# Attention probabilities as matmul weights, and expert weights loaded in parts, in a gated attention and routed FFN kernel

## The edit

The value product swaps its operands: the probabilities (128 rows by 64 tokens) are the weights and 18 columns of `vblk` (two heads' V and their ones) are streamed. The result has the tokens on the partitions, so VectorE reads it straight from PSUM; ScalarE's copy to `oU` and TensorE's transposes of it are gone. The expert weights are loaded by 16 DMAs, one a step from step 6 on, in place of two. Their turning goes layer by layer rather than by expert; ten of the 16 pieces are turned in the draining steps (ended one step before the tokens are counted) and six behind them, where VectorE, not ScalarE, copies the pieces. The warming matmuls ahead of the FFN are gone, and VectorE takes the same order of work in the draining steps as before them.

```diff
     TB = 8
     COUNTED = NP + 8
-    W_LOOP = 2 * NE - 2
-    WARM = 4
+    W_LOOP = NE + 2
     EB = (NE - 1).bit_length()
     LAST = 10
...
         tokT_ps, qk_ps = b4[:, 0:256], b4[:, 0:256]
-        o_ps = b5[:, 0:256]
         arr_ps = b5[:, :].bitcast(F16).rearrange("p (a g t) -> p a g t", a=2, g=G)
-        pv_ps = b6[:, 0:256].rearrange("p (g b t) -> p g b t", g=2, b=2)
+        o_ps = b6[:, 0:256].rearrange("p (r c) -> p r c", c=32)[:, :, 0:18]
         y_ps, logit_ps, rank_ps = b6[:, 288:416], b6[:, 416:416 + NE], b6[:, 432:432 + NE]
...
         probT = sb("probT", [P, 2, PR, P])
         rden = sb("rden", [P, 2, PR, 2])
-        oU = sb("oU", [P, 2, 2 * P])
         attn = sb("attn", [P, 2, H, D])
         attnT = sb("attnT", [P, 2, P])
...
         def weights_of(n):
-            first = NP + 2
-            steps = NP + LAST - first
-            return range(W_LOOP * (n - first) // steps, W_LOOP * (n + 1 - first) // steps) if n >= first else ()
+            ends = (0, 0, 2, 4, 6, 8, 9, 10, 10, 10)
+            return range(ends[n - NP - 1], ends[n - NP]) if n > NP else ()
         def weights(w):
-            return w % 2, w // 2
+            return w // NE, w % NE
         def lows_of(w):
-            return (w + 1) // 2
+            return max(0, min(w, NE))
         def weight_bank(w):
...
             load_context(4, 0)
             load_context(5, 1)
-            sp.dma_start(w1raw[:, :, :], W1.rearrange("e (c f) d -> f (e c) d", f=P)).then_inc(s("ld_ew"), 16)
-            sp.dma_start(w2raw[:, :, :].rearrange("p (e c) f -> p e (c f)", e=NE),
-                         W2.rearrange("e d f -> d e f")).then_inc(s("ld_ew"), 16)
+            def load_expert(w):
+
+                layer, e = weights(w)
+                dst = (w1raw, w2raw)[layer][:, e * FC:(e + 1) * FC]
+                if layer == 0:
+                    sp.dma_start(dst, W1[e].rearrange("(c f) d -> f c d", f=P)).then_inc(s("ld_ew"), 16)
+                else:
+                    sp.dma_start(dst.rearrange("p c f -> p (c f)"), W2[e]).then_inc(s("ld_ew"), 16)
+
             for p in range(VB, NP):
                 load_bias(p, p % 2)
                 if p + 2 < NP:
                     load_context(p + 2, (p + 2) % VB)
+                if 0 <= p - 6 < 2 * NE:
+                    load_expert(p - 6)
             sp.wait_ge(s("filler_set"), 2)
...
             def step(n, phase):
                 par = phase % 2
-                p = n - 4
-                if live(p):
-                    b = (par - 4) % 2
-
-                    wait(act, "pv_done", p + 1)
-                    wait(act, "o_done", p - 1)
-                    nc.scalar.copy(oU[:, b], b6[:, 0:256]).then_inc(s("oU_set"), 1)
                 p = n - 3
                 if live(p):
...
             run_steps(act, work)
-            for w in range(W_LOOP, 2 * NE):
-                keep_weights(w)
-            act.wait_ge(s("table_set"), 2)
             def halves(turn, buf):
...
                         b = (par - 4) % 2
-                        wait(dve, "o_done", p + 1)
+                        wait(dve, "pv_done", p + 1)
                         wait(dve, "oT_done", p - 1)
-                        o = o_ps.rearrange("p (r c) -> p r c", c=32)[:, :, 0:18].rearrange("p r (h c) -> p r h c", c=9)
+                        o = o_ps.rearrange("p r (h c) -> p r h c", c=9)
                         v.reciprocal(rden[:, b], o[:, :, :, 8]).then_inc(s("rden_set"), 1)
                         wait(dve, "rden_set", p + 1)
...
                         v.tensor_tensor(place2[:, b], rank_ps, onehot[:, b], ALU.mult).then_inc(s("rank_read"), 1)
-                if n < NP:
-                    normalise_and_maximum()
-                    read_sums()
-                else:
-                    read_sums()
-                    normalise_and_maximum()
+                normalise_and_maximum()
+                read_sums()
                 p = n - 5
...
                                     ).then_inc(s("ew_lo"), 1)
+            def keep_weights(w):
+
+                dve.wait_ge(s("ewT_done"), w + 1)
+                layer, e = weights(w)
+                if w == W_LOOP:
+                    dve.wait_ge(s("ew_hi"), W_LOOP)
+                v.tensor_copy(w2T[:, e * F:(e + 1) * F], weight_bank(w)).then_inc(s("ew_hi"), 1)
+
             def work(n, phase):
...
             v.tensor_copy(onehotT16[0:NE, :], b5[0:NE, 0:NT]).then_inc(s("onehotT_set"), 1)
             v.tensor_copy(onehotT16[32:32 + NE, :], b5[0:NE, 0:NT]).then_inc(s("onehotT_set"), 1)
-            split_weights(W_LOOP)
+            keep_weights(W_LOOP)
+            keep_weights(W_LOOP + 1)
             dve.wait_ge(s("b1sel_done"), 1)
             v.tensor_copy(b1sel[:].rearrange("p c k -> p (c k)"), b6[:, 0:FC * NT]).then_inc(s("b1sel_set"), 1)
-            split_weights(W_LOOP + 1)
+            for w in range(W_LOOP + 2, 2 * NE):
+                keep_weights(w)
             def normalise(turn, buf):
...
                 for r in range(g * G, g * G + G):
-                    j = slice(32 * (r % G), 32 * (r % G) + 32)
                     for c in range(2):
-                        last = mm(pv_ps[j, g, c, :], vblk[:, (phase - 3) % VB, r, c, :], probT[:, b, r, c * T:(c + 1) * T],
+                        tok = slice(c * T, c * T + T)
+                        last = mm(o_ps[tok, r, :], probT[:, b, r, tok], vblk[:, (phase - 3) % VB, r, c, 0:18],
                                   start=True, stop=True)
                 return last
...
                     wait(pe, "maxparts_set", p + 1)
                     tr(maxT_ps, maxparts[:, b].rearrange("p a h -> p (a h)"), identb[:]).then_inc(s("maxT_done"), 1)
-                p = n - 4
-                if live(p):
-                    b = (par - 4) % 2
-
-                    wait(pe, "oU_set", p + 1)
-                    wait(pe, "arrT_set", capped(n - 1, NP))
-                    wait(pe, "attn_set", p)
-                    for g in range(2):
-                        last = tr(o_ps[:, g * P:(g + 1) * P], oU[:, b, g * P:(g + 1) * P], ident[:])
-                    last.then_inc(s("o_done"), 1)
-
                 if live(n - 5) or live(n - 7):
...
                     b = (par - 5) % 2
                     wait(pe, "oT_set", p + 1)
-                    wait(pe, "oU_set", capped(n - 3, NP))
+                    wait(pe, "attn_set", capped(n - 3, NP))
                     if p == 0:
                         pe.wait_ge(s("adds_o"), 6)
...
                         pe.wait_ge(s("wrT_set"), 1)
                     wait(pe, "arrT_set", p)
-                    wait(pe, "attn_set", n - 3)
                     for a in range(2):
                         for g in range(G):
...
                         wait(pe, "logit_set", min(n - 7, NP))
                     wait(pe, "rank_read", n - 8)
+                    wait(pe, "attn_set", p)
                     pv(phase, b, 0)
                 p = n - 1
...
                 if w == 0:
-                    pe.wait_ge(s("ld_ew"), 32)
+                    pe.wait_ge(s("ld_ew"), 16 * 2 * NE)
                     pe.wait_ge(s("score_set"), NP)
                 if w == 2:
...
             run_steps(pe, work)
+            turn_weights(W_LOOP)
             pe.wait_ge(s("tile_cols"), 2)
             mm(b7[0:1, 64:64 + P], t_row[:], ident[:], start=True, stop=True)
             pe.wait_ge(s("pack_set"), TB + 1)
             mm(b7[0:1, 64 + P:64 + P + NT // TB], t_we[:], pack[:], start=True, stop=True).then_inc(s("table_done"), 1)
             pe.wait_ge(s("tile_onehot"), 1)
             tr(b5[0:NE, 0:P], tile_onehot[:], ident[:]).then_inc(s("tile_onehotT"), 1)
-            turn_weights(W_LOOP)
+            turn_weights(W_LOOP + 1)
+            turn_weights(W_LOOP + 2)
             pe.wait_ge(s("onehotT_set"), 1)
             for c in range(FC):
                 last = mm(b6[:, c * NT:(c + 1) * NT], b1rows[:, c * P:(c + 1) * P], onehotT[:], start=True, stop=True)
             last.then_inc(s("b1sel_done"), 1)
-            turn_weights(W_LOOP + 1)
+            for w in range(W_LOOP + 3, 2 * NE):
+                turn_weights(w)
             pe.wait_ge(s("table_set"), 2)
             words = [pe.value_load(table_e[0:1, turn:turn + 1], min_val=0, max_val=(1 << TB * EB) - 1)
                      for turn in range(NT // TB)]
-            for _ in range(WARM):
-                mm(b4[:, :], ident[:], w1raw[:, 0:FC, :].rearrange("p c d -> p (c d)"), start=True, stop=True)
             pe.wait_ge(s("b_set"), 3)
             pe.wait_ge(s("onehotT_set"), 3)
```

## The computation

```python
q, k, v = heads(ln(x) @ Wq.T + bq), heads(ctx @ Wk.T + bk), heads(ctx @ Wv.T + bv)
scores = q @ k.T * D ** -0.5 + attn_mask + bias + bias      # bias is (64, 16, 64, 64)
probs = softmax(scores)
out = probs @ v                                             # per head: 64x64 by 64x8
x = x + tanh(g_x) * (out.reshape(B, T, E) @ Wo.T + bo)
xf = ln(x).reshape(-1, 128)
e = argmax(xf @ Wr.T + br)
h = relu(xf @ W1[e].T + b1[e])                              # 128 -> 512
x = x + tanh(g_f) * (h @ W2[e].T + b2[e])                   # 512 -> 128
```

## Where the time went without the edit

| what | before |
|---|---|
| runs, us | 367.02, 371.82, 372.08 (median 371.82) |
| profiled execution, us | 367.92 |
| its span, us | 366.1 |
| TensorE, busy share of the span | 85% (310.1 us) |
| VectorE | 72% (264.3 us) |
| ScalarE | 63% (231.0 us) |
| GpSimd | 57% (210.1 us) |
| mask additions on GpSimd, one a step | 32, 2.36 us each |
| start of the mask additions that follow 35.38 us | 42.06, 55.35, 61.20, 67.67 |
| start of the last ones | 220.23, 227.85 |
| value product on TensorE | 1024 instructions, 28.6 us busy |
| granted TensorE clock, 50 to 55, 55 to 60 us | 0.97, 0.50 |
| granted TensorE clock, 259 to 271 us | 0.50 |
| first FFN tile reaches TensorE | 274.98 |

### One profiled run, no edit

One profiled execution on the slowest core, in us unless ns is written; L12 is line 12 of the kernel. 1 busy time (PEld: TensorE's weight loads), 2 busy tenths in 40 slices (PEclk: granted clock), 3 DMA queues, 4 the chain that ended last, 5 costly groups with the idle time before them and its releaser, 6 DMA issues. The chain is left out here.

```text
span 366.1 us, 13531 instructions
## 1 busy us (share of the span) xinstructions
PE 310.1 (85%) x4507; PEld 261.7 (71%) x4507; DVE 264.3 (72%) x882; ACT 231.0 (63%) x713; POOL 210.1 (57%) x359
## 2 busy tenths in 40 slices
PE   0497758999999999999999997766599999999990
PEld 0375547878878787878878785655457989899980
DVE  3665544878798999999899998648426777777750
ACT  1364655899999999898989986456214443434430
POOL 6425807577777868777787866536201445444442
PEclk9999996999999999999999999699559999999997
DMA  5983996556657475665748562000220222222200
GB/s 115 199 175 70 298 259 105 108 92 112 110 91 129 77 129 95 114 109 95 127 76 136 86 114 36 8 19 25 84 51 19 64 69 57 60 74 60 72 24 0
DMA packets 85810, 34.24 MB, mean 94 GB/s; under 512 B 70088, under 2 KB 81754, under 8 KB 85744
## 3 DMA queue, kind: packets, MB, share of 16 engines
q1 hardware_dynamic: 81600, 28.50, 40.5%
q0 software_dynamic: 2272, 4.33, 4.7%
q10 hardware_dynamic: 1872, 0.54, 0.7%
HBM read 28.41 MB, written 5.41 MB: 92 GB/s over the span
## 5 line engine op out<-in xcount | busy, mean ns | idle before, releaser
L450 POOL TENSOR_TENSOR bias_m<-bias_in,halfmask 128x1024 f32<-128x1024 f32 x32 | 75.5, 2360 | 6.8 <-DMA bias_in<-in_fside_Bx16xSxS_dram 6.8
L474 POOL DMA_INDIRECT out_dram<-ffn_tiles,tile_in x39 | 38.0, 974 | 63.1 <-DVE ffn_tiles L1010 60.6
L1116 PE MATMUL scoreT_ps<-ident,score 128*128 128x128 f32 x256 | 51.4, 294 | 0.5 <-issue 0.4
L1118 PE MATMUL scoreT_ps<-maxT,pick 128*128 128x128 bf16 x256 | 49.1, 229 | 0.0
L779 DVE SCALAR_TENSOR_TENSOR score<-bias_m,score_ps 128x1024 f32<-128x1024 f32 x32 | 39.1, 1220 | 10.1 <-POOL bias_m L450 9.8
L1312 PE MATMUL bank<-w2T,ffn_tiles 128*128 x312 | 45.2, 288 | 0.0
L428 POOL DMA_INDIRECT routed_rows<-row_out,dest x32 | 33.1, 1034 | 18.8 <-issue 17.3
L1116 PEld LDWEIGHTS scoreT_ps<-ident,score 128*128 128x128 f32 x256 | 38.5, 151 | 5.1 <-issue 0.7
L1312 PEld LDWEIGHTS bank<-w2T,ffn_tiles 128*128 128x128 f32 x312 | 37.7, 191 | 2.7
L650 ACT CAST ffn_tiles<-bank 128x128 f16<-128x128 f32 x39 | 10.3, 266 | 45.4 <-PE bank L1286 45.3
L802 DVE TENSOR_REDUCE negmax<-score 128x16 f32<-128x1024 f32 x32 | 38.7, 1209 | 0.1
(11 more groups left out here) (218 smaller groups left out, 924.4 us busy)
## 6 DMA issues: line engine op xcount, KB each, us to landing
bias_in<-in_fside_Bx16xSxS_dram SPq DMA_DIRECT2D x64, 256.0 KB, 4.6
tile_in<-routed_rows SPq DMA_DIRECT2D x39, 68.0 KB, 1.8
ctx_in<-in_ctx_dram SPq DMA_DIRECT2D x32, 64.0 KB, 4.2
w2raw<-in_L_ffn_W_dram SPq DMA_DIRECT2D x1, 2048.0 KB, 16.7
out_dram<-ffn_tiles,tile_in POOLq DMA_INDIRECT x39
routed_rows<-row_out,dest POOLq DMA_INDIRECT x32, 3.8
routed_rows<-filler SPq DMA_DIRECT2D x5, 68.0 KB, 1.8
routed_rows<-filler ACTq DMA_DIRECT2D x4, 68.0 KB, 1.7
```

The lines of the kernel that those rows point to most:

```text
L450: nc.gpsimd.tensor_tensor(bias_m[:, b], bias_in[:, b], halfmask[:, :].rearrange("p (a s) -> p a s", a=1).to_broadcast([P, H, T]), ALU.add) ...
L474: nc.gpsimd.indirect_dma_start(out=out_rows, out_offset=bass.IndirectOffsetOnAxis(ap=tile_in[:, buf, W_ID:W_ID + 1].bitcast(U32), axis=0), ...
L1116: mm(o, score[:, b, 2 * r:2 * r + 2, :].rearrange("p h s -> p (h s)"), ident[:], is_transpose=True, start=True, stop=False, skip_group_che ...
L1118: last = mm(o, pick[:, r, :], maxT[:, b], start=False, stop=True, skip_group_check=True)
```

## Expected

The prediction took two chains as tight in the attention loop: VectorE with GpSimd, about 6.36 us a step, and nearly full TensorE. Terms 1 - 8 - 6 - 2 = -15 us, from 367 to 372 us, gave 355 us, range 347 to 366.

## On the chip

Run time went down by 3.6%.

The changed kernel takes 356.44 us (median of 4 runs, 353.44 to 358.74) against 369.83 us (4 runs, 367.02 to 372.08) for the kernel before: a ratio of 0.964, 95% interval 0.952 to 0.975. The profiled executions have spans of 355.7 and 366.1 us.

The account below looks back on a forecast made before the run.

Parts of the forecast that it names:

- The value product would break even on TensorE, and the step stay at 6.36 us: Attention loop: about 0.5 us a step freed on TensorE against 0.35 to 0.7 us more for products; step held by VectorE and GpSimd.
- The 1 us that it counted for steps in which TensorE does not break even: Attention loop: 1 us added in all for steps where the swapped value product costs TensorE more than it frees.
- The rival of the prediction, 60 ns for each product: Value product: at 60 ns or more each, TensorE sets the step at about 6.9 us, 30 steps return 15 us, time 370 us.
- -8 us for the load in one piece: Early attention loop: sixteen loads of expert weights close the bias tile's 6.78 us wait and the half-clock stretch behind it: -8 us.
- -6 us between attention and FFN: Behind the loop: ScalarE's 5.55 us delay and 5.39 us of warming go, six half-clock weight turns come: net -6 us.
- -2 us for the draining steps, by the lost copy and transposes: Draining steps of the attention: they lose a copy and two transposes, which saves 2 us.

## Looking back

### Why the prediction held in its main terms, and which one missed

The kernel became faster because of what came with the swap of operands, not because of the swap. With the two companion parts alone (expert weights in sixteen loads; new order of the weight turning without warming matmuls) and the value product as it was, the kernel took 355.3 us, and the whole change 356.4 us, from 368 to 370 us. Each companion alone gave 361.3 us (the loads) and 362.5 us (the order). The swap itself gave nothing: VectorE and GpSimd set the step of the loop, and on TensorE the swap takes about as much as it frees.

- **The value product would break even on TensorE, and the step stay at 6.36 us.** It held in its sum. The step is 6.357 us against 6.363. Copy and transposes are gone: 0.25 us of waiting and 0.27 us until the next instruction starts (the 0.44 us of their row is the duration of two that overlap). Each of 32 product instructions takes 36 ns instead of 24 (0.38 us), at the lower edge of the 35 to 45 ns estimated. The rest of the balance the prediction did not have: with the transposes gone TensorE reaches the turning of the scores before ScalarE has copied the row maxima, and 0.23 us a step are lost there. The 1 us that it counted for steps in which TensorE does not break even does not show: the 23 steps from the 8th to the 31st mask addition differ by 0.02 us. The chain GpSimd mask addition, VectorE's small operation, score addition set the step all along: with the mask addition halved (mask and bias of eight heads left out), the pitch fell to 6.246 us with the swap and to 6.259 us without it. The Trainium skill says the same of the chip, in "SBUF — State Buffer", section "Who interferes with whom": a VectorE instruction with two SBUF inputs contends with a GpSimd instruction that reads SBUF. The trace agrees: in the kernel before, the small operation has a median of 968 ns with the long mask addition and 216 ns with the halved one. As this chain held the step at 6.36 us, freeing TensorE or ScalarE of more work would not have shortened it either.
- **The rival of the prediction, 60 ns for each product, did not come about.** Weight loads with 64 columns last 138 ns where those with 32 last 110 ns, but they overlap, and the time from one product to the next rose by 12 ns only. The Trainium skill, "TensorE: Matmul & The Clock Gate", section "LDWEIGHTS (loading the stationary operand)", lets a load grow with its columns at 1.2 columns a nanosecond; by that, 32 more columns would add an estimated 27 ns, and the trace agrees with this growth: the single load grew by 28 ns. For the whole load the measurement decides: by the rule 64 columns would take an estimated 53 ns, and 138 ns were measured.
- **-8 us for the load in one piece.** With the loads in parts alone the stretch from the 4th to the 8th mask addition fell by 7.4 us (31.48 to 24.07). In the changed kernel's profiled execution only 4.2 us show. Its mask additions wait for nothing; instead TensorE was granted 0.50 of its clock from 46 to 50 us, and two steps took 7.07 and 8.23 us. The kernel with both companions and the old product took 25.67 us there, at a clock of 0.96. The wait was sized rightly; the dip of the clock behind it, which the -8 us also took for gone, was there in this execution and not in that of the parts alone. The swap does not always bring it: with the swap, both companions and the halved mask addition the stretch took 23.74 us at a clock of 1.00 from 40 to 80 us.
- **-6 us between attention and FFN.** Measured: 6.45 us (18.09 to 11.64 from the token count to the first tile). Taking out the warming matmuls alone gives 4.4 us and costs 0.3 us in the FFN. The other 2.1 us are from the tile plan, which no longer stands behind ScalarE's DMA issues: the table is turned 3.27 us after the count, not 8.01 us. The prediction set six turnings of weights against this gain as if they were new; both kernels turn six pieces between the count and the first tile, but five of them now stand behind the table where two stood. In the changed kernel VectorE turns to the first tile (263.64 us) only behind its last weight copy (263.04 us), so this takes up the rest of the 4.74 us.
- **-2 us for the draining steps, by the lost copy and transposes.** This step failed. From the 31st mask addition to the count the changed kernel takes 35.96 us where the kernel before took 36.66, so 0.7 us are gained in place of 2, and the kernel with the product, copy and transposes put back takes 35.17 us. The 32nd addition does come 1.28 us earlier with the swap and VectorE's new order of work (6.35 us after the 31st in place of 7.63), but the drain behind it is 2.07 us longer (29.61 against 27.54). The granted clock over its first 7 us was 0.76 with the swap and 1.00 without it. With the swap and the halved mask addition that clock was 1.00 too, and the drain took 27.97 us, so up to 1.6 of the 2.07 us may be the clock. How much the swap itself costs or gives there stays open, since the halved mask addition may shorten the first of these steps; that copy and transposes are worth 2 us is not shown. The new order alone had 34.60 us there against 36.66 before, the one gain that the experiments show in the draining steps, again with more clock (1.00 in its first 7 us against 0.76).

The sum was -15 us; the medians differ by 13.4 us and the spans of the profiled executions by 10.4 us. That it came out so near is in part luck: the 1 us that the loop did not cost covers most of what the draining steps did not give, and TensorE broke even with a wait in it that was not counted.

### What to carry to other kernels

Follow the chain that sets the step through engines that are not the busiest: a VectorE operation that is long for its size, beside a long GpSimd one, is a wait, and work taken off TensorE or ScalarE then brings nothing. Work that is taken out may have hidden another engine's copy; what stood behind it can then wait for that copy, with hardly any idle time in the profile to show it. A large load that is needed late belongs in pieces among the steady transfers, not ahead of them in one. An engine that must issue DMAs should have nothing queued behind them that another engine waits for, and warming matmuls are worth their time only if the rows behind them show it.

### What the runs showed of the hardware

TensorE's granted clock fell at different places in executions of the same code. The kernel before and the one without the warming matmuls are equal up to the FFN; their clock in 40 slices of the span (about 9 us each):

```profile
PEclk9999996999999999999999999699559999999997
```

```profile
PEclk9996996999999999999999999885557999999997
```

The slice of 0.6 near 30 us is in the second and not in the first. In the changed kernel, TensorE had waited 1.10 us for the probabilities ahead of 43.62 us before the clock fell near 45 us. In the kernel before it had been idle for 5.05 us, and the clock fell near 55 us. The four steps from the 4th to the 8th mask addition took 27.30 us with such a dip (changed kernel) and 24.07 us without it (loads in parts alone, with the old product). What the dip follows from was not tested.

With two operands swapped, the product of 128 rows, 64 tokens and 18 columns in 32-bit floats streams 18 columns where 64 were streamed and still takes 1.5 times as long (36 against 24 ns): with twice the columns of weights, fewer streamed ones save nothing here. The swap also changed where the results go, two groups of 64 partitions in turn where there were four of 32; which of the two makes the pace was not separated.
